# A fused vision and text layer with 16 experts: the text tiles take all experts densely, the grid tiles stay routed

**Profiler page.** How to read it: one execution, slowest core, us unless ns; L and a number is a source line. 1 busy time by engine, 2 the same in 40 slices (tenths; PEclk the granted TensorE clock), 3 DMA queues, 4 the chain that set the end, 5 groups by cost and what they waited for, 6 DMA issues and landing times.

```text
span 4713.9 us, 79914 instructions
## 1 busy us (share of the span) xinstructions
PE 3628.8 (77%) x24896; PEld 3129.2 (66%) x24896; DVE 2993.6 (64%) x9660; ACT 2163.5 (46%) x5266; POOL 3290.6 (70%) x3217
## 2 busy tenths in 40 slices
PE   4676887878779787878878787787878788788832
PEld 2565776767667676766767676676767667676732
DVE  1484857576585757758575765858577585767512
ACT  2354454444445444544544544454455445444401
POOL 0766777777677777777777776777777777777353
PEclk9887897888888788888978888888888889888855
DMA  8759584875848577484847758485775848462422
GB/s 240 244 162 244 162 273 136 242 220 161 246 127 266 148 232 230 148 258 134 269 141 238 224 160 251 126 266 147 227 235 158 252 128 271 141 183 61 113 67 62
DMA packets 922747, 894.63 MB, mean 190 GB/s; under 512 B 123866, under 2 KB 804442, under 8 KB 922200
## 3 DMA queue, kind: packets, MB, share of 16 engines
q1 hardware_dynamic: 785800, 577.28, 41.2%
q0 software_dynamic: 136528, 312.25, 22.9%
HBM read 562.75 MB, written 328.03 MB: 189 GB/s over the span
## 4 chain that ended last, share of the span: by engine, by line
POOL 34%; PE 22%; issue 14%; SPq 9%; DMA 9%; DVE 7%; ACT 5%; POOLq 0%; DVEq 0%; ACTq 0%
POOL gath L737 12%; POOL xs_d L753 12%; POOL ya L769 10%; PE ps L846 3%; PE ps L989 3%; PE ps L860 3%; DMA xg<-xs_d 3%; PE ps L997 3%; DMA fm<-in_x 2%; SPq L656 2%; PE ps L921 2%; SPq L683 2%; PE ps L791 2%; SPq L690 2%; SPq L684 2%
## 5 line engine op out<-in xcount | busy, mean ns | idle before, releaser
L737 POOL DMA_INDIRECT gath<-table,idx x2048 | 2099.4, 1025 | 866.7 <-issue 694.5
L769 POOL DMA_INDIRECT ya<-ys_d,row x576 | 580.8, 1008 | 347.8 <-issue 170.4
L1193 DVE TENSOR_TENSOR prod<-gath,corner_w 128x1024 f32<-128x1024 f32 x512 | 621.8, 1218 | 317.0 <-PE ps L846 191.9
L846 PE MATMUL ps<-const,prod 128*128 128x128 f32 x4096 | 618.3, 301 | 247.0 <-DVE prod L1193 228.5
L753 POOL DMA_INDIRECT xs_d<-xm,row x576 | 600.7, 1043 | 190.6 <-issue 175.0
L846 PEld LDWEIGHTS ps<-const,prod 128*128 128x128 f32 x4096 | 534.3, 158 | 282.9 <-DVE prod L1193 238.0
L860 PE MATMUL ps<-w_kv,samp_t 128*128 128x128 f32 x4096 | 635.2, 305 | 8.8 <-ACT kv_sb L1013 8.0
L860 PEld LDWEIGHTS ps<-w_kv,samp_t 128*128 128x128 f32 x4096 | 589.6, 219 | 69.2 <-issue 58.0
L1013 ACT ACTIVATE rows<-ps 128x512 f32<-128x512 f32 x512 | 305.3, 596 | 436.2 <-PE ps L791 424.4
L943 PEld LDWEIGHTS ps<-v_sb,probs_t 128*128 128x128 f32 x2880 | 383.0, 204 | 174.2 <-issue 100.9
L943 PE MATMUL ps<-v_sb,probs_t 128*128 128x64 f32 x2880 | 402.0, 283 | 120.9 <-DVE h L1201 66.3
(11 more groups left out here) (162 smaller groups left out, 6023.1 us busy)
## 6 DMA issues: line engine op xcount, KB each, us to landing
table<-rows SPq DMA_DIRECT2D x224, 1024.0 KB
fm<-in_x SPq DMA_DIRECT2D x256, 512.0 KB
wx<-w_d SPq DMA_DIRECT2D x832, 128.0 KB
gath<-table,idx POOLq DMA_INDIRECT x2048
table<-rows SPq DMA_DIRECT2D x32, 960.0 KB
xg<-xs_d SPq DMA_DIRECT2D x208, 130.0 KB
ys_d<-yx SPq DMA_DIRECT2D x208, 128.0 KB
xs_d<-xm,row POOLq DMA_INDIRECT x576
```

The source lines that it names most:

```text
L737: pool.indirect_dma_start(out=gath[:, n % NG, p, :], out_offset=None, in_=tables[par], in_offset=bass.IndirectOffsetOnAxis(ap=idx[:, par, ...
L769: pool.indirect_dma_start(out=ya[:, k, t, :], out_offset=None, in_=ys_d[par], in_offset=bass.IndirectOffsetOnAxis(ap=row[:, par, n:n + 1], ...
L846: last = pe.matmul(bank(0, p * P, p * P + P), prod[h][:, (p * 2 + dx) * P:(p * 2 + dx + 1) * P], ident, is_transpose=True, start=(dx == 0) ...
L1193: return dve.tensor_tensor(o, a, b, op)
```

**Old kernel.**

| | before |
|---|---|
| median of 3 runs | 4717.06 us (4699.27 to 4728.25) |
| the profiled execution | 4715.75 us |
| its span | 4713.9 us, 79914 instructions |
| TensorE busy | 3628.8 us (77%) |
| VectorE busy | 2993.6 us (64%) |
| ScalarE busy | 2163.5 us (46%) |
| GpSimd busy | 3290.6 us (70%) |
| read from and written to HBM | 562.75 MB, 328.03 MB |

**Task.**

```python
h = concatenate([tok(x), txt], axis=1)           # 32 x (1024 + 128) x 64
h = h + attn(layernorm(h))
h = h + ffn(layernorm(h))

def ffn(x):                                      # E=16, F=128, K=2
    gate_logits = x @ gate_w + gate_b
    topk_vals, topk_idx = top_k(gate_logits, K)
    topk_w = softmax(topk_vals)
    h = relu(einsum('bsh,ehf->bsef', x, w1) + b1)
    expert_out = einsum('bsef,efh->bseh', h, w2) + b2
    sel = take_along_axis(expert_out, topk_idx[..., None], axis=2)
    return layernorm(x + sum(topk_w[..., None] * sel, axis=2)) * gamma + beta
```

**Change tried.** The two text tiles of a pair leave the routing. They are transposed once from xm, and for each four experts and each of the two tiles a dense group (TXG = 8 in all) runs both layers with weights loaded in one transfer for two groups; text_sum multiplies by the gates, which are zero for the experts that were not chosen, and adds over the experts. The grid's tokens keep scatter, blocks and fetch, with 16 tiles in place of 18 and 48 blocks in place of 52 (ROWG = 12 groups). The orders in TURNS and LAST are all new; here only GpSimd's steady one is shown (p: gather of one tile, 8 transfers; f: one fetch; c: one scatter). The route's rank matmuls go with the number of tiles, 18 to 16.

```diff
-SLOTS = 2 * ST_N
-NBLK = 52
-MG = NBLK // 4
+SLOTS = 2 * QT_N
+NBLK = 48
+ROWG = NBLK // 4
+TXG = 2 * (E // 4)
+MG = TXG + ROWG
...
-        order += [(name, (g,)) for name in ("expert_turn", "expert_copy", "expert_1", "expert_relu", "expert_2",
-                                            "expert_out", "expert_store")]
-        if g + 2 < MG:
-            order += [("expert_load", (g + 2,))]
+        if g == 0 or g >= TXG:
+            order += [("expert_turn", (g,)), ("expert_copy", (g,))]
+        order += [(name, (g,)) for name in ("expert_1", "expert_relu", "expert_2", "expert_out")]
+        if g < TXG:
+            order += [("text_sum", (g,))] * (3 if g > 1 else 2)
+            if g % 2:
+                order += [("expert_load", (g // 2 + 2,))]
+        else:
+            order += [("expert_store", (g,))]
+            if g + 2 < MG:
+                order += [("expert_load", (g - TXG // 2 + 2,))]
...
-FIRST_PART = 3
+FIRST_PART = TXG + 3
...
     "gpsimd":
-        "pppppppffffffffffffffffffpffffffffffffffffppffpccccccccccccccccccccccccccccccccccccppppp",
+        "pppppppffffffffffffffffpppffffffffffffffffccccccccccccccccccccccccccccccccpppppp",
...
             def expert_load(pair, par, n):
...
+                if n < TXG // 2:
+                    sp.dma_start(wx[slot][:], w_d[4 * n:4 * n + 4].rearrange("e p c -> p e c")).then_inc(wx_in[slot].sem, 16)
+                    return
...
             def expert_turn(pair, par, g):
...
+                if g == 0:
+                    pe.wait_ge(*ranks_rd.rise(pair, 2))
+                    pe.wait_ge(*ln_x.rise(pair, 12))
+                    for b in range(2):
+                        last = pe.transpose(bank(2, b * P, b * P + P)[0:XW], xm[:, par, b, QT_N, :], ident)
+                    last.then_inc(xgt_ps.sem, 1)
+                    return
...
             def expert_1(pair, par, g):
...
                 for n in range(4):
-                    last = pe.matmul(bank(2, n * P, n * P + P), wx[g % 2][0:XW, n, 0:F],
-                                     xgt[0:XW, n * P:n * P + P], start=True, stop=True)
+                    m = g % 2 if g < TXG else n
+                    last = pe.matmul(bank(2, n * P, n * P + P), weights_of(g)[0:XW, n, 0:F],
+                                     xgt[0:XW, m * P:m * P + P], start=True, stop=True)
...
+            def text_sum(pair, par, g):
+                y, b, e = yx[g % 2], g % 2, 4 * (g // 2)
+                dve.wait_ge(*yx_sb.rise(pair, g + 1))
+                dve.wait_ge(*text_g.rise(pair, 1))
+                step(tt(y[:], y[:], text_w[:, 0, b, e:e + 4].unsqueeze(2).to_broadcast([P, 4, C]), ALU.mult))
+                yield
+                settle()
...
+                total = text_p[:] if e else text_y[:, par, b, :]
+                last = red(total, y[:].rearrange("p n c -> p c n"))
...
+                tt(text_y[:, par, b, :], text_y[:, par, b, :], text_p[:], ALU.add).then_inc(text_ok.sem, 1)
...
             def combine(pair, par, b):
...
-                tt(out_sb[:], ya[:, 0], xm[:, par, b, :, 0:C], ALU.add).then_inc(ya_rd.sem, 1)
+                step(tt(out_sb[:, QT_N], text_y[:, par, b, :], xm[:, par, b, QT_N, 0:C], ALU.add))
+                yield
+                settle()
+                tt(out_sb[:, 0:QT_N], ya[:, 0], xm[:, par, b, 0:QT_N, 0:C], ALU.add).then_inc(ya_rd.sem, 1)
```

More of the change, by code:

```diff
@@ L175, in route_stages @@
 def route_stages():
-    return [("route_marks", ()), ("route_ranks", ()), *[("route_places", ())] * 11]
+    return [("route_marks", ()), ("route_ranks", ()), *[("route_places", ())] * 11, *[("text_gates", ())] * 2]
 def scatter_stages():
@@ L190, in expert_stages @@
             order += [("expert_load", (0,)), ("expert_load", (1,))]
-        order += [(name, (g,)) for name in ("expert_turn", "expert_copy", "expert_1", "expert_relu", "expert_2",
-                                            "expert_out", "expert_store")]
-        if g + 2 < MG:
-            order += [("expert_load", (g + 2,))]
+        if g == 0 or g >= TXG:
[9 more added lines that the diff above has]
+                order += [("expert_load", (g - TXG // 2 + 2,))]
     return order
 def fetch_stages(b):
-    return [("fetch", (b, j)) for j in range(2 * ST_N)]
+    return [("fetch", (b, j)) for j in range(2 * QT_N)]
 def end_stages(b):
@@ L227, in first_gathers @@
     return [("gather", (n,)) for n in range(NG)]
-FIRST_PART = 3
+FIRST_PART = TXG + 3
 TURNS = {
     "tensor":
-        "xxtxtkxtkaxgtgaxgkagagxtagxaxgskxgssxqgtgxsaqgsxtgkgsgxqagxqkxgskxgtxgqxasxaxtqgsxtgxaxgkxgtgxtxqsxk"
-        "xsxqgtagsqkaaqgkgssaqtgskqagagqaqaaqtaggkgtgagkgaagtgagkgtgggkgtgkgtgkgggrgtgkgkgagtgaaaatsaksqsaskq"
-        "tsqasaqsskqaqsstaqgtqaskgskaktqssaqtktqaqsakaqaqtqkaaaxkxtxkxtxaxkaaxaxx",
+        "xxtxtkxtkxgtgakgatxgaaaxgagxssxtkgqxsatxgsqxsgkgxqtxgkgsxgagxagxtxsgsqgxkgtxgaxgkgxqsxgqsxtqkxtagsqa"
+        "xtxkgsagqtgkgaqtgssqagsqakqgaaqaqagagkggtgaagkagkgagtgkggtgkgtgkgtgrgkgtgxgkgtgxkgxagaxgaaatasxsksqs"
+        "axqtsaxqksxaqsgtxsqasgqxkaastqsxsqktkxaxaqxkxqsaqxssqatxaqkqtqxakaxaatxtxkxktaxkaaxaxx",
@@ L237 @@
     "scalar":
-        "xxttkaxtagaxkgtagaagaxtggavkxagxsgkxgqtsgqsggvxggsxqkgtkgxxqkgsxxqtgvtgxstxgggxtxkgqqxtsxgkqqgvkstgk"
-        "qqgtgsqgvqkgqqtggkgagaagagtavgaktggkgggvtgakgtgkgvetggggekggtkevgagaagagaakataasvtkqgsqskqssqkqtqstv"
-        "qqtgkksvstqketeeqkqqtvskqqtvqkxkxtkxavtxaaakaavxxa",
+        "xxttkxtagkgatxgaaaaagtaxgagvkxstqsxgkxgtsgvqgxqkgxggstgxgkxgtgsxqvgxkgsggxqtxkqtqkgxtvxsqggktggqtsqg"
+        "vkqggqskqgqqggtggaagvkaagkagatvgkggtgkggtgkgtvgaktgggkgtgxgkvagxagagatagakxaaeeeavstsqxgqskqtssqxgqv"
@@ L241 @@
+        "kqkxtsqstkexqtkeeqxsvqqqxstkvqqktqvxxtkxtkxaavktaakaaxvxa",
     "vector":
[L242 to L245, removed]
@@ L246 @@
-        "avvvvxvvvvvvvvaaaaaavaaxaaaavaaa",
+        "wawaaxawwaaaaaaaaaaawvvxwwvvaaxvvwaavvvvvvxavavxaavwaawaavxvvvavawxwavvvaxaavvvwwvvavvvvaxvvvvaawaav"
+        "waaavvvavavvaawaaaaaaaaaaaaaaaavwvvvvvvveveeeaaavaeeeeaaawwavvavvveaeveeeevaaaraavvevvwaewrvraraeara"
+        "rvavvaaaaaaaraavevrrrrvvrxrwwvrgggggggggggvgeeegxggggggeeeeegggwegvaxvgaexvvexaaagvaggxxaevaaaxxavav"
+        "vvwxaxxaavaevvvxavxeeeeeeeggeeeaeeewxaeevevgeeeaeeeveexgxaagxxageexxexgxxgavxavwaaxvavvvxvvawvvvvvvv"
+        "avxxawvxvvavwaxaaaaaaaawaaaaaavvvvvvxvvvvvvvvaaaaaaaaxaaaavvaaa",
@@ L247 @@
     "gpsimd":
[L248 removed]
+        "pppppppffffffffffffffffpppffffffffffffffffccccccccccccccccccccccccccccccccpppppp",
     "sync":
[L250 removed]
+        "ggxxgxxgxgxxxggxgxgxxhxgxxxgggggggggggxxgehgxgxxxexxxxxx",
 }
@@ L253 @@
     "tensor":
[L254 to L257, removed]
+        "xxtxtkxtkxtakatxaaaxaxssxtkqxsatxsqxskxqtxksxaxaxtxssqxktxaxkxqsxqsxtqkxtasqaxtxksaqtkaqtssqasqakqaa"
@@ L258 @@
+        "qaqaaktaakakatktktktrktxktxkxaaxaaatasxsksqsaxqtsaxqksxaqstxsqasqxkaastqsxsqktkxaxaqxkxqsaqxssqatxaq"
+        "kqtqxakaxaatxtxkxktaxkaaxaxxxxxxxaaxaaaxaxssxqxsaxsqxsxqxsxaxaxxssqxxaxxqsxqsxqxasqaxxsaqaqssqasqaqa"
+        "aqaqaaaaaarxxxxxxxxxxxxxxxxxxxxxxxxxxxxxxxxxxxxxxxxxxxxxxxxxxxxx",
     "scalar":
-        "xxtxaataxtakaxaaxkxtxtaxvktxktxktxkttvxxkavtkxstqvxskqssxkqxsqqqstkxxvtqstqqsqkqtksqvkqqqtktkvaaataa"
-        "kavtkktakaaaaaaateeaeatvstksqskqstqvkvstqkkqvsqqsqskqqqqsqvqxxqtxxakaataxakaxvttxktaxkxtvkxkvxxaaxaa"
@@ L261 @@
-        "aaxaaxeeeasxqsqsxsqsqxxqsxqqsqqxsqqxqsqqxqxaaaaaaxxxxaxxxxxxxxxxxxxxxxeexxexxxxxxeeeeeeeee",
+        "xxttkxtakatxaaaaataxavkxstqsxkxtsvqxqkxstxkxtsxqvxksxqtxkqtqkxtvxsqktqtsqvkqqskqqqtaavkaakaatvktktkt"
+        "vaktktxkvaxaaataakxaaeeeavstsqxqskqtssqxqvkqkxtsqstkexqtkeeqxsvqqqxstkvqqktqvxxtkxtkxaavktaakaaxvxax"
+        "xxaaxaaaaaaxaxsqsxxsqxqxsxxsxqxsxqxqqxxsqqsqqqsqqqaaaaaaaxxxeeexxxexeexxxxxxxxxxxxxxxxxxxxxxxxxxeeee"
+        "ee",
     "vector":
-        "aaaaawawxaaaaaaaaawwxvvxwwvxvvvvvwxwwwvvvxwvvvvvvvvwvxvavwwvvvvvvvaaaxaaaaaavwvvaaaxvaaavvvaaawavvaa"
@@ L264 @@
[L264 to L268, removed]
@@ L269 @@
-        "eeeeeeeeeeeeeeeeeeeeeeeee",
+        "wawaaxawwaaaaaaaaaaawvvxwwvvaaxvvwaavvvvvvxavavxaavwaawaavxvvvavawxwavvvaxaavvvwwvvavvvvaxvvvvaawaav"
+        "waaavvvavavvaawaaaaaaaaaaaaaaaavwvvvvvvveveeeaaavaeeeeaaawwavvavvveaeveeeevaaaraavvevvwaewrvraraeara"
+        "rvavvaaaaaaaraavevrrrrvvrxrwwvrveeexeeeeewevaxvaexvvexaaavaxxaevaaaxxavavvvwxaxxaavaevvvxavxeeeeeeee"
+        "eeaeeewxaeeveveeeaeeeveexxaaxxaeexxexxxavxavwaaxvavvvxvvawvvvvvvvavxxawvxvvavwaxaaaaaaaawaaaaaavvvvv"
+        "vxvvvvvvvvaaaaaaaaxaaaavvaaaaaaxaaaaaaaaaaaaxaaxaaxaaxaaaaaaxaaxaaxaaaaxaaaaaaaaaaaaaaaaaaaaaaaaaaae"
@@ L270 @@
+        "eeeaaaaeeeeaaaaaeaeeeeeaaaraaeerrrerrrerrrrrxrreeexeeeeeexexexxxexxxxxexxeeeeeeeeeeeeexeeeeeeeeeeexx"
+        "xxeexxexxxxxxxxxxxxxxxxxxxxxeeeeeeeeeeeeeeeeeeeeeeeeeeeeeeeeeeeeeeeeeeeeeeeeeeeeeeeeee",
     "gpsimd":
-        "ppppppppffffffffffffffffffpccccccccccccccccccccccccccccccccccccpppfffffffffffffffffffccccccccccccccc"
-        "cccccccccccccccccccccfffffffffffffffffffffffffffffffffffffffffffffffffffffffffffffffffffffff",
```

(144 more changed lines are left out.)

**Effect.** New time over old: 0.9703, so faster.

| | before | after |
|---|---|---|
| median | 4711.41 us (8 runs) | 4573.36 us (8 runs, 4558.65 to 4582.84) |
| ratio to before, 95% interval | | 0.9703 (0.9684 to 0.9722) |
| span of the profiled execution | 4713.9 us | 4569.1 us |
| start to the second pair's first scatter | 777.2 us | 762.9 us |
| the next 12 periods | 3301.5 us, 275.1 each | 3139.5 us, 261.6 each |

The three stretches are cut at the first scatter of a pair (the second and the fourteenth). They sum up to the change: -14.3 - 162.0 + 31.5 = -144.8 us between the two spans. The steady periods gained more than the whole, and the end gave part of it back.

A forecast was written before the change was run, and what follows sets the result against it. The prediction took GpSimd's indirect transfers to bound the kernel: 4717 - 170 (fewer transfers) - 7 (end) = 4540 us, plus some 40 us of TensorE holding GpSimd up, gave 4580 us, between 4520 and 4665 us.

The forecast's parts named there:

- GpSimd sets the pace, with no time left for waiting: Steady stretches: 208 us of GpSimd's indirect transfers plus 203 gaps of 0.34 us fill the 277 us period.
- the gather's mean gap of 0.37 us: Steady stretches: the gap after each gather transfer, ending on its own issue, against 0.30 us for scatter and fetch.
- 1.33 us for each transfer, 10.6 us a period, 170 us in all: Scatter and fetch on GpSimd: 8 fewer a pair at 1.33 us with gap save 10.6 us, over 16 pairs 170 us.
- 16 us more of TensorE: Expert matmuls, each period: 28 more for each layer add about 16 us, taking TensorE to 238 us of 266 us.
- VectorE's added work: VectorE: extra sums and additions of some 12 us, which it was said to have room for.
- TensorE, busier, holds GpSimd up by 2 to 3 us more a period, 40 us in all: Through the four gather buffers: TensorE delays GpSimd 2 to 3 us in each of 15 periods, some 40 us.
- The end 7 us shorter: After the last route: dense groups run while the scatter still goes, and one serial group of about 7 us falls away.
- The strongest other side: Steady periods: TensorE can't give up idle time, each grows 16 us, about 4950 us; slower by over 1% had chance 0.07.
- That side's milder price: Same rival, steady periods: only a third of the 16 us of added matmuls shows, ending at 4780 us.

**Why the prediction was right, and where two of its steps missed.**

The cause of the measured outcome is the number of GpSimd's indirect transfers. The change takes 128 of them out, 8 for each of 16 pairs. The kernel before with only these transfers left out, all else old, took 4580.5 us, 0.9744 of before; the whole change took 0.9703. The changed kernel with 8 a pair put back, into tensors nobody reads, took 4743.0 us, 169.6 us more and 1.0088 of before: with as many transfers as before, the dense groups and the new orders gain nothing. The forecast was 4580 us within 4520 to 4665, and 4573.4 us was measured.

**GpSimd sets the pace, with no time left for waiting: right in the first half.** In 12 steady periods its transfers and the 0.30 us gaps behind them take all but some 9 us of a period before (275.1 us) and all but 2.6 us after (261.6). The prediction took the gather's mean gap of 0.37 us for its own issue; that gap is 0.30 us too, with one long one in each period averaged in, a wait of 3.7 to 10.4 us for the gather buffer.

**1.33 us for each transfer, 10.6 us a period, 170 us in all: right in size.** Transfers put back into the changed kernel cost 1.33 us each. Taken out of the old kernel they gave 124 us by the medians, about 1.0 us each, and 9.7 us a period in its trace, as nearly 1 us of it turned into waiting there.

**16 us more of TensorE: right for the matmuls, wrong for the engine.** The two expert lines grew by 15.7 us a period, but TensorE's busy time only from 222.0 to 223.0 us. The prediction left out that the route's rank matmuls become fewer (3.8 us less with the transposes), and that the granted clock could move: it went from 0.85 to 0.91 in the steady stretch, and the matmuls whose number stayed took 7.9 us less. Part of the rise goes with the shorter period: with the transfers left out of the old kernel, and no matmul added, the clock was 0.87 and TensorE busy for 218.2 us a period. Against that the dense groups and new orders cost 4.8 us. VectorE's added work, put at 12 us, measured 10.4 us a period.

The granted clock was 0.85 with 81% of the stretch busy, 0.91 with 85%, 0.92 with 88% (the dense matmuls done twice), and 0.50 in the last 200 us, where TensorE works less than half the time. The Trainium skill, in "TensorE: Matmul & The Clock Gate", Part 1, says that the engine is throttled by default and that activity releases the throttle; by that rule, the trace agrees. The share alone doesn't give the clock, though: in the stretch from 4305 us of before it was 0.79 with 82% busy.

**TensorE, busier, holds GpSimd up by 2 to 3 us more a period, 40 us in all: this step failed.** GpSimd's wait for the gather buffers fell, from 79.8 us in 12 periods to 30.7, 4.1 us a period less. A wait of 2.7 us a period for stored expert outputs, which the prediction had left out, went as well. The steady period fell by 13.5 us, not by 8. The path from TensorE to GpSimd exists: with the dense matmuls done twice that wait was 103.8 us, and the period grew by 4.5 us. What shortened the wait in the change, the new orders or something else, was not tried apart.

**The end 7 us shorter: this step failed.** From the fourteenth pair's first scatter the end took 666.7 us in place of 635.2, 31.5 us longer. The prediction looked at the dense groups and the blocks of the last pair, and that part held: the last stretch, from the last pair's first scatter, is 15.0 us shorter, where 7 were forecast. What it missed is that the order of the last periods is now the steady one with stages left out. The kernel before with its end formed in that way was 62 us slower, 57.8 us of it in the end. In the changed kernel another order of the end was not tried.

So the forecast time came out within 7 us by luck, because two misses cancel. By the prediction's terms the 12 steady periods gain 12 x (10.6 - 2.5), about 97 us, and start and end together some 40 us. The periods gained 162.0 us, and start and end together lost 17.2 us.

The strongest other side, TensorE unable to give up its idle time, was refuted: TensorE's idle time fell from 53.1 to 38.6 us a period, and even with 64 matmuls a pair more than the change has, the kernel stayed at 0.9835 of before. That side's milder price, 4780 us if a third of the 16 us shows, doesn't follow from its terms either: 4717 + 15 x 16 / 3 is about 4800 us.

**What to carry to other kernels.**

Where one queue is full through the steady stretch, count its operations: here replacing 8 small indirect transfers with 28 more matmuls for each of two layers paid, since the transfers were on the path and most of the matmuls' time wasn't. Ahead of a sum over periods, cut the trace at one recurring instruction and treat the start, the periods and the end apart; a change that makes new orders can win in the periods and lose at the end. Read a long gap named "issue" on such a queue as a possible wait for a buffer.

**What the runs showed of the hardware.**

- An indirect transfer of 128 rows cost GpSimd about the same with rows of 256 and of 1024 bytes: in the kernel before the gather of 1024-byte rows took 1024 ns, the scatter of 260-byte rows 1049 ns, the fetch of 256-byte rows 1015 ns, each with a gap of 0.30 us. The number of rows wasn't varied. The Trainium skill, in "DMA: Bandwidth & Descriptors", section "SWDGE vs HWDGE vs iDMA", says that for GpSimd's transfers a core of GpSimd computes the descriptors in software, a pair for each operation; a cost that doesn't follow the bytes agrees with that.
- Added matmuls raised TensorE's busy time by less than they take: 28 more for each of two layers grew their two lines by 15.7 us a period. Against the kernel before with its transfers left out, busy time rose by 4.8 us (218.2 to 223.0 us, granted clock 0.87 to 0.91). With eight transfers a pair put back into the changed kernel, so 200 a period as before, it was 4.7 us above before (222.0 to 226.7 us, 0.85 to 0.88). Both differences hold the new orders and the fewer rank matmuls too.
- The transfers that stayed became dearer in the changed kernel: the scatter's mean rose from 1049 to 1075 ns and the gather's from 1024 to 1041 ns, with the DMA share up from 0.68 to 0.73 and VectorE's busy share from 68% to 75%. The DMA share alone isn't it: with eight transfers more a pair it was 0.69, and the scatter still took 1079 and the gather 1037 ns, with VectorE busy for 72%. Whether VectorE's work does it was not tried.
